# Product-key stage: splitting of probabilities, expert numbers and input normalisation on GpSimd; their transpose behind the next tile's spread

## Chip, core and metric

The kernel runs as one launch on one core of a Trainium2 chip. The metric is device time in microseconds (us), the median of several runs. The engines are named as in the profile: PE (TensorE), DVE (VectorE), ACT (ScalarE), POOL (GpSimd), SP (SyncE).

## The reference, cut to what matters

A two-layer tower on 2048 tokens (4 x 512) of width 128: a token embedding, attention with 8 heads of 16, a product-key feed-forward layer, attention with 8 heads of 64, and a 16-expert layer. The change lies in the product-key layer alone:

```python
q = (x @ Wq + bq).reshape(-1, 8, 128)               # x: the layer-normed h
s1 = einsum('bhc,hnc->bhn', q[..., :64], keys[:, 0]) # 64 keys per half
s2 = einsum('bhc,hnc->bhn', q[..., 64:], keys[:, 1])
s1t, i1 = top_k(s1, 8);  s2t, i2 = top_k(s2, 8)
all_scores = (s1t[..., :, None] + s2t[..., None, :])  # 64 pairs
all_idx = i1[..., :, None] * 64 + i2[..., None, :]
scores, best = top_k(all_scores, 8)
indices = take_along_axis(all_idx, best)             # 64 experts per token
vals = relu(einsum('bd,bhkd->bhk', x, w_down[indices])) * softmax(scores)
out = einsum('bhk,bhkd->bd', vals, w_up[indices])
```

## The kernel before

The stage works on 16 tiles of 128 tokens (`NT = 16`, four tiles to a batch, `TPB = 4`). It gathers nothing. Expert number e = i1*64 + i2 is written as u*32 + v (u in 0..127, v in 0..31), and for each token a dense 128 x 32 table of probabilities is made by matmuls of one-hot rows. Each engine has its own program, written out by hand, and the order within an engine is the order of the code; engines meet at counted semaphores.

For tile t, in the loop `for t in range(NT)` of each engine:

- DVE: `one_hots(t)` makes `one_v` (L888), `w_v` (one-hot rows times the probability, L891) and four pieces of `one_u` (L897) from `uv` and `psp`. Then `ffn_residual(t - 1)` (L910), `half_max(t + 2)` (L822), three `weigh` (L906) with the two halves of `half_index(t + 2)` (L829) and `pair_scores` (L834) between them, then `pair_best` (L840 to L845) and `expert_numbers(t + 2)` (L848 to L881). DVE works out tile t + 2 while it weighs tile t. With every fourth tile `ln_stats` (L653 to L658) is added, and behind `expert_numbers` stands `ln_scale` (L665), which writes `xn`, the normalised input of the next four tiles.
- `expert_numbers` picks the two key numbers of the best pairs (`ext`, `ij`), inverts the sum of exponentials (`pz`), makes the probability `p32`, splits it into two f16 parts (`uvp[:, 2]` and `uvp[:, 3]`), and turns `ij` into u and v (`uvp[:, 0]`, `uvp[:, 1]`) with the help of `jhi`. `drain` lets an engine finish what it has begun before the next instruction.
- PE: `spread(t, 0, 2)`, `scores(t + 3)`, `spread(t, 2, GP)` (all spreads are L1230, into `quad`), `inner(t + 1)` (L1210), `combine(t)` (L1241), `transpose_uvp(t + 2)` (L1199).
- ACT: copies between PSUM and SBUF, `relu_inner` (L521), the expansion of the indices `i8e` (L530), the exponential (L536), and `copy_uvpT(t + 2)` (L545, L546), which writes `uv` and `psp`, at the end of its tile.
- POOL: `weigh_second(t)`, five multiplications that make the other part of `vals` (L395), and with every fourth tile `rstd_step` (L355). In the attention stages POOL normalises the exponentials (L363).

`one_hots(t)` waits for `uvpT_sb`, so for the chain `expert_numbers` -> `transpose_uvp` -> `copy_uvpT` of its tile; `spread(t)` waits for each piece of `one_u`.

Of the kernel before, what the change touches and what calls it, by code (L numbers as in the profile page):

```python
# [13 lines left out]
def tower(nc, x_idx, val_idx, num_rows, mask_idx, event_table, value_table, tok_w1, tok_b1, tok_w2b2,  # L14
# [7 lines left out]
    P = 128  # L22
# [28 lines left out]
    with ExitStack() as ctx:  # L51
# [126 lines left out]
        jhi = sC.sb("jhi", [P, HK], F16)  # L178
# [3 lines left out]
        pz = sC.sb("pz", [P, 2, H])  # L182
# [92 lines left out]
        best, pexp, uvp_rdy = sem("best_ready"), sem("pexp"), sem("uvp_ready")  # L275
        uvpT_ps, uvpT_sb, onehot = sem("uvpT_in_psum"), sem("uvpT_in_sbuf"), sem("onehot_ready")
# [55 lines left out]
        def _(pool):  # L332
# [79 lines left out]
        def _(act):  # L412
# [159 lines left out]
            for t in range(NT):  # L572
# [4 lines left out]
                copy_weights(t, 2, GP)  # L577
                if t + 1 < NT:
# [9 lines left out]
                if t + 2 < NT:  # L588
                    copy_uvpT(t + 2)
# [58 lines left out]
        def _(dve):  # L648
# [189 lines left out]
            def pair_best():  # L838
                for n in range(H):
                    V.max(b8[:, n, :], pair_s[:, n].rearrange("p a b -> p (a b)"))  # L840
                dve.drain()
                V.tensor_tensor(pe_[:], b8[:], b8[:, :, 0:1].to_broadcast([P, H, TOP]),
# [5 lines left out]
            def expert_numbers(t):  # L848
# [14 lines left out]
                V.scalar_tensor_tensor(p32[:].rearrange("p (h k) -> p h k", h=H), pe_[:], P_UNIT,
                                       pz[:, 1].unsqueeze(2).to_broadcast([P, H, TOP]), ALU.mult, ALU.mult)
                dve.drain()
                V.tensor_tensor(ext[:, :, 0:4], ext[:, :, 0:4], ext[:, :, 4:8], ALU.add)
                if t:
                    dve.wait_ge(uvpT_ps, t)
                V.tensor_copy(uvp[:, 2], p32[:].unsqueeze(1).to_broadcast(both))
                dve.drain()  # L870
                V.tensor_tensor(ext[:, :, 0:2], ext[:, :, 0:2], ext[:, :, 2:4], ALU.add)
                V.tensor_tensor(uvp[:, 3], p32[:].unsqueeze(1).to_broadcast(both), uvp[:, 2], ALU.subtract)
                dve.drain()
                V.tensor_tensor(ij[:], ext[:, :, 0], ext[:, :, 1], ALU.add)
                dve.drain()
                V.tensor_scalar(jhi[:], ij[:, 1], float(NV), None, ALU.is_ge)
                dve.drain()
                V.scalar_tensor_tensor(uvp[:, 0], ij[:, 0:1].to_broadcast(both), 2.0,
                                       jhi[:].unsqueeze(1).to_broadcast(both), ALU.mult, ALU.add)
                V.scalar_tensor_tensor(uvp[:, 1], jhi[:].unsqueeze(1).to_broadcast(both), -float(NV),  # L880
                                       ij[:, 1:2].to_broadcast(both), ALU.mult, ALU.add).then_inc(uvp_rdy, 1)  # L881
# [36 lines left out]
            layer_norm(lnC, 0, 0, TPB)  # L918
            dve.wait_ge(consts, 2)
            for t in range(2):  # L920
# [4 lines left out]
                pair_best()  # L925
                expert_numbers(t)

            for t in range(NT):
# [122 lines left out]
        def _(pe):  # L1051
# [371 lines left out]
```

## Time and profile before

| | us |
|---|---|
| median of 3 runs (lowest to highest) | 1368.13 (1366.05 to 1370.78) |
| the profiled execution, its own time | 1377.66 |
| span of its trace, first to last instruction | 1375.9 |
| the 15 tile cycles of the product-key stage, from the first `one_v` (443.1) to the last (846.2) | 403.1 |

A row of the timeline gives start, duration, engine, line, operation, output <- input, shapes and how many instructions are merged in it; in square brackets, the idle time before it and what ended it. An instruction that has been issued and cannot proceed counts as busy, so a long duration can be a wait inside an instruction.

### The profile page before, as it was taken

The numbers are of one execution on the slowest core, as the hardware profiler recorded it, in microseconds if no ns is written. First come the engines' busy times: TensorE is split into PE (matmuls) and PEld (weight loads), VectorE is DVE, ScalarE is ACT, GpSimd is POOL, SyncE is SP. The second block draws the span as 40 slices with busy tenths as digits, with TensorE's granted clock in tenths as the row PEclk, the third lists the DMA queues.
The fourth block names the chain that finished last, engine by engine and source line by source line (L and its number), as shares of the span: only waits on it lengthen the run. The fifth ranks groups of instructions, "written<-read, shape, count | busy, mean of one in ns | idle before, by whom it ended". The sixth has DMA issues, their size and how long they took to land.

```text
span 1375.9 us, 24081 instructions
## 1 busy us (share of the span) xinstructions
PE 1090.5 (79%) x7848; PEld 835.0 (61%) x7848; DVE 1043.6 (76%) x3087; ACT 688.7 (50%) x1457; POOL 483.3 (35%) x402
## 2 busy tenths in 40 slices
PE   2288585785964798788898878789899898969998
PEld 2255454554643778776787778556565565656675
DVE  3577695776928999999999999288586776845587
ACT  1366584665813344333343433177485675825433
POOL 7354372543710243224322434245162442620000
PEclk9789698997987889999999999899999999988999
DMA  3210000000000000000000001200000000000000
GB/s 79 69 72 1 0 0 0 0 0 0 1 31 1 1 2 2 1 2 1 2 1 2 2 1 40 77 1 1 0 0 0 0 0 0 1 1 1 1 8 23
DMA packets 6425, 14.63 MB, mean 11 GB/s; under 512 B 1855, under 2 KB 4482, under 8 KB 5762
## 3 DMA queue, kind: packets, MB, share of 16 engines
q1 hardware_dynamic: 5314, 11.42, 2.4%
q0 software_dynamic: 1024, 2.10, 0.6%
q8 instruction: 49, 0.80, 0.2%
q14 instruction: 38, 0.31, 0.1%
HBM read 12.47 MB, written 1.05 MB: 10 GB/s over the span
## 4 chain that ended last, share of the span: by engine, by line
DVE 34%; issue 31%; PE 24%; POOL 5%; DVEq 3%; ACT 3%; DMA 0%; POOLq 0%; SPq 0%; ACTq 0%
DVE one_u L897 5%; DVE w_v L891 5%; PE quad L1070 4%; DVE a_eT L694 4%; DVE i L829 3%; PE quad L1322 3%; PE bank L1317 3%; PE quad L1082 3%; POOL wu L345 2%; DVE vals L906 2%; DVE m L822 2%; DVE bi L845 2%; POOL a_en L363 1%; DVE one_v L888 1%; DVE a_negmax L681 1%
## 5 line engine op out<-in xcount | busy, mean ns | idle before, releaser
L363 POOL TENSOR_TENSOR a_en<-a_e,a_rrec 128x512 f32<-128x512 f32 x256 | 265.2, 1040 | 302.6 <-DVE a_rrec L688 292.5
L395 POOL TENSOR_TENSOR vals<-relu_in,g_sb 128x512 f32<-128x512 f32 x80 | 145.3, 1844 | 316.3 <-ACT g_sb L554 290.6
L681 DVE TENSOR_REDUCE a_negmax<-bank 128x1 f32<-128x512 f32 x256 | 175.9, 690 | 41.7 <-PE bank L1268 25.3
L427 ACT ACTIVATE a_e<-bank,a_negmax 128x512 f32<-128x512 f32 x256 | 176.0, 688 | 61.9 <-DVE a_negmax L681 51.1
L1070 PE MATMUL quad<-ident,a_en 128*128 128x128 f32 x1024 | 163.9, 284 | 44.0 <-DVE a_eT L694 36.6
L1070 PEld LDWEIGHTS quad<-ident,a_en 128*128 128x128 f32 x1024 | 110.0, 143 | 136.7 <-issue 120.5
L694 DVE TENSOR_TENSOR a_eT<-quad,a_eT 128x512 fp32r<-128x512 f32 x256 | 172.3, 675 | 4.5 <-ACT a_eT L436 4.2
L1082 PE MATMUL quad<-a_eT,a_v 128*128 128x512 f32 x512 | 174.2, 431 | 1.0 <-DVE a_eT L694 0.9
L436 ACT CAST a_eT<-quad 128x512 fp32r<-128x512 f32 x256 | 147.8, 577 | 15.2 <-PE quad L1070 15.2
L1210 PE MATMUL bank<-xnT,wd 128*128 128x128 f32 x1024 | 129.1, 286 | 4.9 <-ACT relu_in L521 4.9
L1210 PEld LDWEIGHTS bank<-xnT,wd 128*128 128x128 f32 x1024 | 123.2, 197 | 8.7 <-ACT relu_in L521 7.8
L1230 PE MATMUL quad<-w_v,one_u 128*128 128x64 f16 x2048 | 79.1, 201 | 57.0 <-DVE one_u L897 36.3
L1241 PE MATMUL bank<-wu,vals 128*128 128x128 f32 x1024 | 118.6, 277 | 6.1 <-issue 6.1
L1241 PEld LDWEIGHTS bank<-wu,vals 128*128 128x128 f32 x1024 | 117.1, 194 | 6.3 <-issue 6.3
L1230 PEld LDWEIGHTS quad<-w_v,one_u 128*128 128x128 f16 x2048 | 72.7, 103 | 70.2 <-DVE one_u L897 41.6
L521 ACT ACTIVATE relu_in<-bank 128x512 f32<-128x512 f32 x128 | 74.8, 597 | 37.4 <-PE bank L1210 37.4
L897 DVE TENSOR_TENSOR one_u<-iota_u,uv 128x2048 f16<-128x2048 f16 x64 | 92.5, 1506 | 0.0
L1268 PE MATMUL bank<-a_kT,a_qT 128*128 128x512 f32 x256 | 81.3, 404 | 9.6 <-DVE a_v L971 6.9
L1322 PEld LDWEIGHTS quad<-wu,hidT 128*128 128x128 f32 x512 | 66.7, 192 | 31.6 <-issue 27.2
L1082 PEld LDWEIGHTS quad<-a_eT,a_v 128*128 128x128 f32 x512 | 79.6, 190 | 5.9 <-DVE a_eT L694 2.4
L625 ACT ACTIVATE hidT<-bank,b1e 128x512 f32<-128x512 f32 x64 | 44.0, 687 | 62.4 <-PE bank L1317 62.1
L891 DVE TENSOR_TENSOR w_v<-one_v,psp 128x8192 f16<-128x8192 f16 x16 | 72.0, 4498 | 1.2
(207 smaller groups left out, 1818.5 us busy)
## 6 DMA issues: line engine op xcount, KB each, us to landing
wd<-in_pk_down SPq DMA_DIRECT2D x1, 2048.0 KB, 8.2
wu<-in_pk_up SPq DMA_DIRECT2D x1, 2048.0 KB, 13.2
wu<-in_moe_w SPq DMA_DIRECT2D x2, 1024.0 KB
out<-h SPq DMA_DIRECT2D x4, 256.0 KB, 2.3
wd<-in_num_rows SPq DMA_DIRECT2D x1, 512.0 KB
vals<-in_pk_wqT SPq DMA_DIRECT2D x1, 512.0 KB
vals<-in_pk_keys SPq DMA_DIRECT2D x1, 512.0 KB
wd<-in_a_wq SPq DMA_DIRECT2D x1, 512.0 KB
```

The lines of the kernel that those rows point to most:

```text
L363: nc.gpsimd.tensor_tensor(m.en[:, s % 3, :], m.e[:, s % 3, :], m.rrec[:, s % 4:s % 4 + 1].to_broadcast([P, S]), ALU.mult).then_inc(a.nr, 1)
L395: nc.gpsimd.tensor_tensor(*weigh_args(t, c, k, g_sb[:, slot, :])).then_inc(vals_pool, 1)
L427: nc.scalar.activation(m.e[:, s % 3, :], bank[LOGITS[s % 3]][:, :], ACT.Exp, bias=m.negmax[:, s % 4:s % 4 + 1], accum_out=m.rowsum[:, s % ...
L436: nc.scalar.copy(m.eT[:, hd % 2, 0, :, j * P:(j + 1) * P], bank[2 + s % 2].rearrange("p (c n) -> p c n", c=TPB)).then_inc(a.hi, 1)
L681: V.tensor_reduce(m.negmax[:, s % 4:s % 4 + 1], bank[LOGITS[s % 3]][:, :], AX.X, ALU.max, negate=True).then_inc(a.mx, 1)
L694: V.tensor_tensor(part[:, 1], bank[2 + s % 2].rearrange("p (c n) -> p c n", c=TPB), part[:, 0].bitcast(F32), ALU.subtract).then_inc(a.lo, 1)
L897: V.tensor_tensor(one_u[:, c * n:(c + 1) * n], iota_u[:].unsqueeze(1).to_broadcast([P, n, NU, 2]), token_pairs(uv[:, t % 2, 0, c * GT:(c + ...
L1070: last = tp(bank[2 + s % 2][:, c * P:(c + 1) * P], m.en[:, s % 3, c * P:(c + 1) * P], ident[:])
L1082: last = mm(bank[4 + g % 2], m.v[:, c, hd, :], m.eT[:, hd % 2, part, c, :], start=(hd % a.group == 0 and c == 0 and part == 0), stop=(hd % ...
L1210: last = mm(bank[g % 2][:, q * P:(q + 1) * P], wd[:, IG * g + q, :], xnT_tile(t), start=True, stop=True)
L1230: made = mm(quad[:, 2 * (c % 2) + i // half_pair, cols], one_u[:, pair // 2, :, pair % 2], w_v[:, pair // 2, k, :, :, pair % 2].rearrange( ...
L1241: last = mm(bank[6][:, 0:D], vals[:, v, :], wu[:, v, :], start=(v == 0), stop=(v == NV - 1))
```

## The change

- DVE's `expert_numbers` loses seven instructions: `p32`, the two parts of its split, `jhi`, the two for u and v, and (with every fourth tile) `ln_scale`. It gains one small one, `pz[:, 2] = P_UNIT / sum`. The additions of `ext` stay, each still behind a drain. It now signals `z_rdy` and `ij_rdy`.
- POOL gets a function of its own, `expert_numbers(t)`, with seven instructions and four drains, behind `weigh_second(t - 2)`; and `normalise_xn`, four instructions, with every fourth tile.
- The doubling of the first index goes into ACT's expansion of the indices (a multiplication by 2 or 1 in place of a copy).
- PE transposes `uvp` of tile t + 1 between `spread(t, 2, GP)` and `inner(t + 1)`, not tile t + 2 behind `combine(t)`; ACT's `copy_uvpT` moves likewise, ahead of `relu_inner(t + 1, 0, 2)`.

```diff
+            def expert_numbers(t):                         # POOL
+                both = [P, 2, HK]
+                pool.wait_ge(z_rdy, t + 1)
+                nc.gpsimd.tensor_tensor(p32[:].rearrange("p (h k) -> p h k", h=H), pe_[:],
+                                        pz[:, 2].unsqueeze(2).to_broadcast([P, H, TOP]), ALU.mult).then_inc(p_done, 1)
+                pool.drain()
+                if t:
+                    pool.wait_ge(uvpT_ps, t)
+                nc.gpsimd.tensor_copy(uvp[:, 2], p32[:].unsqueeze(1).to_broadcast(both))
+                pool.drain()
+                nc.gpsimd.tensor_tensor(uvp[:, 3], p32[:].unsqueeze(1).to_broadcast(both), uvp[:, 2], ALU.subtract)
+                pool.wait_ge(ij_rdy, t + 1)
+                nc.gpsimd.tensor_scalar(jhi[:, 0], ij[:, 1], float(NV), None, ALU.is_ge)
+                nc.gpsimd.tensor_scalar(jhi[:, 1], ij[:, 1], float(NV), float(NV), ALU.is_ge, ALU.mult)
+                pool.drain()
+                nc.gpsimd.tensor_tensor(uvp[:, 0], ij[:, 0:1].to_broadcast(both), jhi[:, 0:1].to_broadcast(both), ALU.add)
+                nc.gpsimd.tensor_tensor(uvp[:, 1], ij[:, 1:2].to_broadcast(both), jhi[:, 1:2].to_broadcast(both), ALU.subtract)
+                pool.drain()
+                nc.gpsimd.engine_nop().then_inc(uvp_rdy, 1)
...
             for t in range(NT):
                 weigh_second(t)
                 if t % TPB == 0 and t // TPB + 1 < B:
                     rstd_step(lnC, t // TPB + 1, TPB)
+                    normalise_xn(t // TPB + 1)
+                if t + 2 < NT:
+                    expert_numbers(t + 2)
...
-                    last = nc.scalar.copy(i8e[:, s], i8[:, :, s, :].rearrange("p h a -> p a h")
-                                          .unsqueeze(3).to_broadcast([P, TOP, H, TOP]))
+                    last = nc.scalar.mul(i8e[:, s], i8[:, :, s, :].rearrange("p h a -> p a h")
+                                         .unsqueeze(3).to_broadcast([P, TOP, H, TOP]), 2.0 - s)
...
                 spread(t, 2, GP)
+                if 2 <= t + 1 < NT:
+                    transpose_uvp(t + 1)
                 if t + 1 < NT:
                     inner(t + 1, t + 3 if t + 3 < NT else None)
                 combine(t)
-                if t + 2 < NT:
-                    transpose_uvp(t + 2)
```

DVE, the end of one tile and the head of the next, before (`bab`, `pz`, `ext`, `ij` and `uvp` are steps of `expert_numbers`):

```order
L857 TENSOR_TENSOR ext<-bab,iota 128x1024
L859 RECIPROCAL pz<-pz 128x8
L862 TENSOR_TENSOR ext<-ext,i8e 128x1024
L863 SCALAR_TENSOR_TENSOR p<-pe_,pz 128x64
L866 TENSOR_TENSOR ext<-ext 128x2x256
L869 CAST uvp<-p 128x128
L871 TENSOR_TENSOR ext<-ext 128x2x128
L872 TENSOR_TENSOR uvp<-p,uvp 128x128
L874 TENSOR_TENSOR ij<-ext 128x128
L876 TENSOR_SCALAR jhi<-ij 128x64
L878 SCALAR_TENSOR_TENSOR uvp<-ij,jhi 128x128
L888 TENSOR_TENSOR one_v<-iota_u,uv 128x2048
```

The same place of DVE in the changed kernel:

```order
L895 TENSOR_TENSOR ext<-bab,iota 128x1024
L899 RECIPROCAL pz<-pz 128x8
L901 TENSOR_SCALAR pz<-pz 128x8
L903 TENSOR_TENSOR ext<-ext,i8e 128x1024
L905 TENSOR_TENSOR ext<-ext 128x2x256
L907 TENSOR_TENSOR ext<-ext 128x2x128
L911 TENSOR_TENSOR ij<-ext 128x128
L918 TENSOR_TENSOR one_v<-iota_u,uv 128x2048
L921 TENSOR_TENSOR w_v<-one_v,psp 128x8192
```

The instructions that write `p`, `jhi` and `uvp` are gone from between the additions, and `one_v` follows `ij` directly. (L880, the second that writes `uvp` from `jhi`, stood behind L878 and is gone too.)

POOL in the changed kernel, from one tile's five weighings to the next tile's; before, the weighings followed each other with nothing between:

```order
L396 TENSOR_TENSOR vals<-relu_in,g_sb 128x64x8 x5
L401 TENSOR_TENSOR p<-pe_,pz 128x64
L406 CAST uvp<-p 128x128
L408 TENSOR_TENSOR uvp<-p,uvp 128x128
L410 TENSOR_SCALAR jhi<-ij 128x64
L411 TENSOR_SCALAR jhi<-ij 128x64
L413 TENSOR_TENSOR uvp<-ij,jhi 128x128
L414 TENSOR_TENSOR uvp<-ij,jhi 128x128
L416 ISA
```

Seven small instructions have come between, of 64 or 128 elements a partition, and the last is the signal `uvp_rdy`.

PE, one tile from its second half of the spread on, before (L1230 spread, L1210 inner, L1241 combine, L1199 the transposes of `uvp`):

```order
L1230 MATMUL quad<-w_v,one_u 128x64 x64
L1210 MATMUL bank<-xnT,wd 128x128 x32
L1241 MATMUL bank<-wu,vals 128x128 x32
L1199 MATMUL bank<-ident,uvp 128x128 x4
L1230 MATMUL quad<-w_v,one_u 128x64 x64
```

The same in the changed kernel:

```order
L1257 MATMUL quad<-w_v,one_u 128x64 x64
L1226 MATMUL bank<-ident,uvp 128x128 x4
L1237 MATMUL bank<-xnT,wd 128x128 x32
L1268 MATMUL bank<-wu,vals 128x128 x32
L1257 MATMUL quad<-w_v,one_u 128x64 x64
```

The four transposes have moved from behind `combine` to ahead of `inner`, and are those of a tile one lower.

## Rows read from the trace of the kernel before

**Rows 1.** The page: span, and DVE in 40 slices (tenths busy).

```profile
span 1375.9 us, 24081 instructions
DVE  3577695776928999999999999288586776845587
```

**Rows 2.** Two ordinary tiles: stretch, length, busy PE, PEld, DVE, ACT, POOL, PE clock.

```profile
524.50:551.60 27.10, 23.11 (x279) 21.04 (x278) 26.14 (x100) 10.92 (x23) 8.75 (x5) 1.00 0.01 2
583.10:610.30 27.20, 24.09 (x264) 20.88 (x264) 26.24 (x101) 10.77 (x23) 9.24 (x5) 0.87 0.01 2
```

**Rows 3.** Waits from 497 to 805 us (11 tiles): total, times, longest.

```profile
PE quad L1230 <- DVE one_u L897: 22.4, 11, 3.0
```

**Rows 4.** Timeline of DVE, the end of one tile's expert numbers.

```profile
521.46 0.69 DVE L862 TENSOR_TENSOR ext<-ext,i8e 128x1024 f16<-128x1024 f16 x1
522.06 0.22 DVE L863 SCALAR_TENSOR_TENSOR p<-pe_,pz 128x64 f32<-128x64 f32 x1
522.36 0.42 DVE L866 TENSOR_TENSOR ext<-ext 128x512 f16<-128x512 f16 x1
...
522.99 0.29 DVE L871 TENSOR_TENSOR ext<-ext 128x256 f16<-128x256 f16 x1
...
523.56 0.23 DVE L874 TENSOR_TENSOR ij<-ext 128x128 f16<-128x128 f16 x1
...
524.53 1.22 DVE L888 TENSOR_TENSOR one_v<-iota_u,uv 128x2048 f16<-128x2048 f16 x1
```

**Rows 5.** Timeline of DVE, the normalisation of a batch's input.

```profile
582.11 1.11 DVE L665 TENSOR_SCALAR xn<-h,mv,rstd 128x128 f32<-128x128 f32 x4
583.13 1.22 DVE L888 TENSOR_TENSOR one_v<-iota_u,uv 128x2048 f16<-128x2048 f16 x1
```

**Rows 6.** Timeline of DVE: second and third `one_u`, then third and fourth.

```profile
531.30 2.35 DVE L897 TENSOR_TENSOR one_u<-iota_u,uv 128x2048 f16<-128x2048 f16 x2
532.44 3.66 DVE L897 TENSOR_TENSOR one_u<-iota_u,uv 128x2048 f16<-128x2048 f16 x2
```

**Rows 7.** Timeline of POOL, same place; then L395 by its line (min/median/max ns).

```profile
533.29 1.72 POOL L395 TENSOR_TENSOR vals<-relu_in,g_sb 128x512 f32<-128x512 f32 x1 [15.49 <-ACT g_sb L554]
...
L395 POOL TENSOR_TENSOR vals<-relu_in,g_sb x80: 1472/1567/5675, 452.6 to 869.5; 128x512 f32<-128x512 f32 x80
```

**Rows 8.** `w_v`: groups of 497 to 805 us, then the last tile's timelines, DVE and POOL.

```profile
L891 DVE TENSOR_TENSOR w_v<-one_v,psp 128x8192 f16<-128x8192 f16 x11 | 48.7, 4425 | 0.8
...
847.55 5.58 DVE L891 TENSOR_TENSOR w_v<-one_v,psp 128x8192 f16<-128x8192 f16 x1
...
846.35 2.50 POOL L395 TENSOR_TENSOR vals<-relu_in,g_sb 128x512 f32<-128x512 f32 x1
...
848.81 5.67 POOL L395 TENSOR_TENSOR vals<-relu_in,g_sb 128x512 f32<-128x512 f32 x1
```

**Rows 9.** POOL's groups by form: busy us, mean ns, idle before.

```profile
L363 POOL TENSOR_TENSOR a_en<-a_e,a_rrec 128x512 f32<-128x512 f32 x256 | 265.2, 1040 | 302.6 <-DVE a_rrec L688 292.5 <-PE quad L1070 9.8
L373 POOL TENSOR_TENSOR st<-st,phalf 128x32 f32<-128x32 f32 x4 | 21.8, 5438 | 56.6 <-DVE st L764 56.6
L355 POOL TENSOR_TENSOR rstd<-veps,mhalf 128x4 f32<-128x4 f32 x16 | 16.6, 1039 | 56.5 <-DVE veps L658 56.4
...
L386 POOL CAST ident<-ident 128x128 f16<-128x128 f32 x1 | 0.3, 290 | 0.0
...
L1416 POOL MEMSET const-float32-1.0<- 128x1 f32 x1 | 0.1, 99 | 0.0
```

**Rows 10.** Timeline of PE in one tile: transposes, first spread, last spread, inner.

```profile
529.44 0.39 PE L1199 MATMUL bank<-ident,uvp 128*128 128x128 f16 x4
531.44 2.28 PE L1230 MATMUL quad<-w_v,one_u 128*128 128x64 f16 x64 [1.62 <-DVE one_u L897]
...
539.31 1.13 PE L1230 MATMUL quad<-w_v,one_u 128*128 128x64 f16 x32 [1.31 <-DVE vals L906]
540.27 3.96 PE L1210 MATMUL bank<-xnT,wd 128*128 128x128 f32 x32
```

More of the change, by code:

```diff
@@ L177, in tower @@
         ij = sC.sb("ij", [P, 2, HK], F16)
-        jhi = sC.sb("jhi", [P, HK], F16)
+        jhi = sC.sb("jhi", [P, 2, HK], F16)
         uvp = sC.sb("uvp", [P, 4, 2, HK], F16)
@@ L395, in weigh_second, with normalise_xn @@
                     nc.gpsimd.tensor_tensor(*weigh_args(t, c, k, g_sb[:, slot, :])).then_inc(vals_pool, 1)
+            def expert_numbers(t):
[17 more added lines that the diff above has]
+                nc.gpsimd.engine_nop().then_inc(uvp_rdy, 1)
+            def normalise_xn(i):
+                if i:
+                    pool.wait_ge(lnC.ps, i * TPB)
+                pool.drain()
+                for j in range(TPB):
+                    last = nc.gpsimd.tensor_scalar(xn[:, j, :], h_tile(i * TPB + j), mv[:, j, 0:1], rstd[:, j:j + 1],
+                                                   ALU.subtract, ALU.mult)
+                last.then_inc(lnC.xn, 1)
             rstd_step(lnC, 0, TPB)
+            normalise_xn(0)
+            expert_numbers(0)
+            expert_numbers(1)
             for t in range(NT):
@@ L836, in pair_scores, with pair_best @@
                 dve.drain()
-            def pair_best():
+            def pair_best(t):
                 for n in range(H):
@@ L858, in expert_numbers @@
                                 iota8[:].unsqueeze(1).to_broadcast([P, 2, TOP, HK]), ALU.is_equal)
+                if t:
+                    dve.wait_ge(p_done, t)
                 V.reciprocal(pz[:, 1], pz[:, 0])
                 dve.drain()
+                V.tensor_scalar(pz[:, 2], pz[:, 1], P_UNIT, None, ALU.mult).then_inc(z_rdy, 1)
                 dve.wait_ge(i8e_rdy, t + 1)
                 V.tensor_tensor(ext[:], ext[:], i8e[:].rearrange("p s a h k -> p s a (h k)"), ALU.mult)
[L863 to L864 removed]
                 dve.drain()
                 V.tensor_tensor(ext[:, :, 0:4], ext[:, :, 0:4], ext[:, :, 4:8], ALU.add)
[L867 to L869 removed]
                 dve.drain()
                 V.tensor_tensor(ext[:, :, 0:2], ext[:, :, 0:2], ext[:, :, 2:4], ALU.add)
[L872 removed]
                 dve.drain()
[L874 to L881, printed above, removed]
+                if t:
+                    dve.wait_ge(uvp_rdy, t)
+                V.tensor_tensor(ij[:], ext[:, :, 0], ext[:, :, 1], ALU.add).then_inc(ij_rdy, 1)
             def token_pairs(row, n, values):
@@ L924, in _ @@
                 pair_scores()
-                pair_best()
+                pair_best(t)
                 expert_numbers(t)
@@ L945, in _ @@
                 if ahead:
-                    pair_best()
+                    pair_best(t + 2)
                     expert_numbers(t + 2)
-                if t % TPB == 0 and t // TPB + 1 < B:
-                    dve.wait_ge(lnC.ps, t + TPB)
-                    ln_scale(lnC, t // TPB + 1, t + TPB, TPB)
             ffn_residual(NT - 1)
@@ L1254, in _ @@
                 spread(t, 2, GP)
+                if 2 <= t + 1 < NT:
+                    transpose_uvp(t + 1)
                 if t + 1 < NT:
```

14 lines of the change are left out of this document (8 added, 6 removed).

## The prediction, made before the changed kernel ran

> **What bounds the kernel now.** I read the page first. In its forty slices DVE stands at nine tenths in every slice of the stage that the change touches, and nowhere else for long [rows 1]. Then the busy time by stretch over two ordinary tile cycles of 27.1 and 27.2 us: DVE is busy for 26.1 and 26.2 us of them, PE for 23.1 and 24.1, ACT and POOL for 11 and 9 [rows 2]. The 1 us that DVE lacks is its dozen drains of about 0.08 us each, not waits for others. The waits say the same from PE's side: in eleven tiles PE waits 22.4 us, 2.0 a tile, for the first `one_u` before its spread [rows 3]. So the stage runs at DVE's pace; a microsecond taken from DVE in each tile shortens each cycle by as much until PE's wait is used up. A tile at the lower mean clock (0.87 of full speed) has 1 us more of PE work than one at 1.00 [rows 2], which leaves such a tile less than the mean. In the tile that I follow PE waits 1.62 us [rows 10].
>
> **What leaves DVE.** The end of the expert numbers, before: `ext` times `i8e` from 521.46 to 522.15, `one_v` of the next tile at 524.53 [rows 4]. After: a drain of 0.08 (L863 ends at 522.28, L866 starts at 522.36), addition 0.42, drain, addition 0.29, drain, `ij` 0.23, together 522.15 + 3 x 0.08 + 0.94 = 523.33; with no drain before it the next instruction starts some 0.08 earlier, as L863 does in front of L862's end. `one_v` at 523.25 instead of 524.53 is 1.28 us. The added scaling of `pz` costs what L863 now costs there, 522.28 - 522.15 = 0.13. Net 1.15 us a tile, and 16 tiles have it (14 in the loop, 2 ahead of it, where DVE is also the engine in the chain): 18.3 us. The normalisation of `xn` stands in the loop three times and delays `one_v` by 583.13 - 582.11 = 1.02 us each [rows 5]: 3.1 us. Gross gain 21.4 us.
>
> **What comes back as collision.** POOL's new instructions are small, and POOL is busy for only 9 of 27 us [rows 2], so its own time is no bound. But the fourth `one_u` shows a price. Two undisturbed `one_u` take 2.35 us, 1.13 and then 1.22; the third and fourth take 3.66 [rows 6], 1.31 longer, while one of POOL's weighings (at least 1.47 alone) begins at 533.29 and lasts 1.72 [rows 7]. In the last tile `w_v` takes 5.58 us instead of 4.43, while the weighing recorded from 846.35 to 848.85 is under way, and the next weighing, from 848.81, lasts 5.67 [rows 8]. The two engines take turns by whole instructions: each `one_u` or `w_v` waits for POOL's instruction and that one for DVE's. What DVE loses to a POOL instruction of duration d is d - 0.16 if it follows directly (1.31 for 1.47) and d - 0.32 behind a drain (1.15 for 1.47), since the drain and the hand-over are covered.
>
> The Trainium skill (SBUF — State Buffer, Who interferes with whom) states it as a rule that speaks against this change: the port pair that both engines use is an exclusive lock, held for the whole instruction, and a DVE instruction with two SBUF inputs contends with a POOL instruction that reads SBUF. By that rule taken whole the sum would be 1381, by no collision at all 1347 (both below); the turn-taking above agrees with it, save that the hand-over covers a part.
>
> How long are the seven? The trace has no such small ones on POOL. From below: one column 0.10, a cast of 128 elements 0.29; from above for two operands: 1.04 for 512 elements [rows 9]. I take 0.15 as fixed part and the rest in proportion: two operands of 128 elements 0.15 + 0.89/4 = 0.37, of 64 elements 0.26, a cast 0.29, one operand of 64 elements 0.22. Now in turn:
> - `p32` and the first half of the split meet an addition behind a drain: 0.26 and 0.29 are under 0.32, no loss. The second half: 0.37 - 0.32 = 0.05.
> - `jhi` waits for `ij` and gets its turn behind `one_v`, ahead of `w_v` (drained): 0. The second `jhi` behind `w_v`: 0.22 - 0.16 = 0.06. u and v behind the first and second `one_u`: 0.21 each.
>
> That is 0.05 for 16 tiles and 0.48 for 15 (tile 0's fall beside searches): 8.0 us. The weighing that now delays the fourth `one_u` still does, once. `xn` on POOL lies beside the searches of `pair_best`; I put 0.1 for each of three, and 0.2 for the first `xn`, which is on the path and gets a drain: 0.5 in all. Net 21.4 - 8.0 - 0.5 = 12.9 us.
>
> **What is moved at no cost.** `uvp` is ready some 9 us after `one_v` starts, for PE's transposes behind the last spread, 539.31 + 1.13 = 540.44, 16 us after `one_v` [rows 10]: 7 us of cover; without it the delay falls on `inner`, then on PE's wait. The transposes (0.39 us) are on PE as before [rows 10]. ACT copies them while PE makes the first `inner` group. The queue behind POOL's new wait for `ij` is the weighings, due 8.75 us after `one_v` (533.29 against 524.53); without that cover they would delay `combine`. In ACT's expansion a multiplication by a constant replaces a copy. PE's wait of 1.62 goes to about 0.9, and stays a wait.
>
> **The sum.** 1377.66 for the profiled execution less 12.9 is 1364.8; the median of the runs is 0.7% below that execution, so 1368.1 - 12.8 = 1355.
>
> **Rivals.**
> - *POOL's fixed part is large.* The power on 4 columns takes 1.04 us and on 32 columns 5.44 [rows 9]: 0.157 a column and 0.41 fixed. With 0.41 in each two-operand instruction: 0.57 for 128 elements, 0.49 for 64. Losses 0.17 + 0.25 + 0.09 + 0.41 + 0.41 = 1.3 a tile, 20.5 us; 21.4 - 20.5 - 0.5 is nothing, 1368. Against it: the cast's 0.29 in all.
> - *No cover at the hand-over (slower).* The 0.16 and 0.32 come from long instructions. If DVE pays each short one whole, 0.26 + 0.29 + 0.37 + 0.22 + 0.22 + 0.37 + 0.37 = 2.1 a tile, 16 times 33.6 us, against 21.4 - 0.5: 12.7 slower, 1381. Its place is between `ext` and the third `one_u`; it decides from 1.3 us of loss a tile on. Against it: in both measured collisions DVE lost less than POOL's duration. The rule of the Trainium skill (SBUF — State Buffer, Who interferes with whom), that the loser fully blocks, is this rival if taken to the letter.
> - *The small ones slip past.* They find DVE in drains and cost nothing: 21.4 gained, 1347. PE's wait of 1.62 would still cover 1.33 a tile.
> - *POOL's first weighing slides behind the fourth `one_u`*, if u and v come late: the 1.3 us of today's collision go too, 14 times 1.1 us more, 1340. Against it: u and v should be through by 9 us.
>
> **Chances.** The forecast 0.53, with 1350 to 1362 as its own range (fixed part 0.10 to 0.30); large fixed part 0.17; whole price 0.13; no collision 0.12; weighing slides 0.05. A difference under 0.3% (4 us) can't be told from none here. Faster 0.53 + 0.12 + 0.05 = 0.70; same 0.17; slower 0.13. The range from 1345 to 1370 holds the forecast, no collision and the large fixed part, 0.82.
>
> **What the profile after would show.** DVE: `one_v` directly behind `ij`; between L903 and L918 of the changed kernel about 1.9 us against 3.07 now. `w_v` about 4.4, the first three `one_u` of a tile together about 4.0 instead of 3.5, the fourth still 2.5. POOL: two-operand instructions of 128 elements at 0.37 without their waits. Cycles of 26.4 instead of 27.1. PE still waits for `one_u`, not for `uvp`. I am wrong if POOL's small instructions last 0.5 us or more on their own, if one of them costs the additions a turn each, or if PE's wait for `one_u` vanishes and that for the transposes grows.

## The result, and the profile after

| | before | after |
|---|---|---|
| median of 10 runs each (lowest to highest), us | 1368.81 (1366.05 to 1370.78) | 1364.61 (1363.32 to 1366.76) |
| the profiled execution, its own time | 1377.66 | 1364.92 |
| span of its trace | 1375.9 | 1363.1 |

The ratio is 0.9973, with a 95% interval of 0.9964 to 0.9982: 4.2 us came off, and not 12.9. The time lies inside the range that was given, and the gain is a third of the forecast.

The two spans can't be compared as they stand. The trace of before has an embedding at its front, which the change doesn't touch, that ends 10 to 12 us later than in the other traces of this case. So I compare the stretch from the end of the first attention to the last `combine`: 499.6 us before, 495.4 after. That is 4.3 less, and agrees with the medians. The page of after, its span and DVE in 40 slices, answers to [rows 1]:

```profile
span 1363.1 us, 24162 instructions
DVE  4697685976828999999999997387585876844587
```

DVE is the full engine of the stage, as before. Two ordinary tiles by stretch (stretch, length, busy PE, PEld, DVE, ACT, POOL, PE clock), against [rows 2]:

```profile
517.40:543.90 26.50, 22.14 (x269) 19.94 (x268) 25.68 (x95) 10.86 (x23) 18.85 (x12) 1.00 0.01 1
...
543.90:570.40 26.50, 22.39 (x246) 18.73 (x245) 25.83 (x97) 9.93 (x22) 21.22 (x14) 0.87 0.01 2
```

POOL shows 19 to 21 us busy instead of 9. Most of that is not work: an instruction that waits for its turn counts as busy. The timeline of POOL from one tile's end to its weighings:

```profile
516.85 0.43 POOL L408 TENSOR_TENSOR uvp<-p,uvp 128x128 f16<-128x128 f32 x1
517.45 1.28 POOL L410 TENSOR_SCALAR jhi<-ij 128x64 f16<-128x64 f16 x1 [0.17 <-DVE ij L911]
518.70 4.59 POOL L411 TENSOR_SCALAR jhi<-ij 128x64 f16<-128x64 f16 x1
523.43 1.02 POOL L413 TENSOR_TENSOR uvp<-ij,jhi 128x128 f16<-128x128 f16 x1
524.41 1.40 POOL L414 TENSOR_TENSOR uvp<-ij,jhi 128x128 f16<-128x128 f16 x1
526.07 7.65 POOL L396 TENSOR_TENSOR vals<-relu_in,g_sb 128x512 f32<-128x512 f32 x4 [0.25 <-ACT g_sb L590]
```

And DVE's, the end of the expert numbers and the one-hots, against [rows 4] and [rows 6]:

```profile
515.37 0.68 DVE L903 TENSOR_TENSOR ext<-ext,i8e 128x1024 f16<-128x1024 f16 x1
516.13 0.42 DVE L905 TENSOR_TENSOR ext<-ext 128x512 f16<-128x512 f16 x1
516.63 0.29 DVE L907 TENSOR_TENSOR ext<-ext 128x256 f16<-128x256 f16 x1
517.00 0.36 DVE L911 TENSOR_TENSOR ij<-ext 128x128 f16<-128x128 f16 x1
517.28 1.21 DVE L918 TENSOR_TENSOR one_v<-iota_u,uv 128x2048 f16<-128x2048 f16 x1
...
518.57 4.42 DVE L921 TENSOR_TENSOR w_v<-one_v,psp 128x8192 f16<-128x8192 f16 x1
522.91 3.99 DVE L927 TENSOR_TENSOR one_u<-iota_u,uv 128x2048 f16<-128x2048 f16 x3
```

The first `jhi` stands behind `one_v`, the second (4.59) behind `w_v`, u behind the first `one_u` and v behind the second: the queueing that was forecast, instruction by instruction. From L903 to L918 it is 1.91 us, and was 3.07. The first three `one_u` take 3.99. So the ordinary tile did what the prediction says, and the gain was lost at the ends of the stage and in single tiles. The stretches of the stage, all from the starts of instructions in the two traces:

| stretch | before | after | difference | foreseen |
|---|---|---|---|---|
| power for `rstd` to the first transposition of `xn` | 2.31 | 7.16 | +4.85 | +0.2 |
| from there to tile 0's sum (`pz`) | 17.94 | 17.59 | -0.35 | 0 |
| from there to the first `one_v` | 17.77 | 16.71 | -1.06 | -2.2 |
| first `one_v` to that of tile 14 | 388.76 | 379.88 | -8.9 | -11.4 |
| tile 14 to tile 15 | 14.34 | 16.48 | +2.1 | +0.5 |
| tile 15's `one_v` to the end of its `combine` | 33.85 | 32.82 | -1.0 | 0 |
| sum | | | -4.3 | -12.9 |

More than half of what is missing lies in the first line. POOL's timeline there, after and then before:

```profile
394.13 1.02 POOL L356 TENSOR_TENSOR rstd<-veps,mhalf 128x4 f32<-128x4 f32 x1 [10.96 <-DVE veps L694]
398.00 3.14 POOL L423 TENSOR_SCALAR xn<-h,mv,rstd 128x128 f32<-128x128 f32 x4 [2.85 <-issue]
```

```profile
405.08 1.01 POOL L355 TENSOR_TENSOR rstd<-veps,mhalf 128x4 f32<-128x4 f32 x1 [10.94 <-DVE veps L658]
```

The power ends at 395.15 and the first `xn` starts at 398.00. In between stands only a drain, POOL waits for nothing that the profile shows ("issue"), and in the loop the same drain costs 0.15 to 0.25. Then `xn` takes 3.14 us for four, 0.78 each, where DVE took 1.12 for four:

```profile
406.12 1.12 DVE L665 TENSOR_SCALAR xn<-h,mv,rstd 128x128 f32<-128x128 f32 x4 [1.13 <-POOL rstd L355]
```

The cycles of the loop, from `one_v` to `one_v`, starting with tile 0:

```
before 28.42 25.77 27.25 27.07 31.52 27.14 27.43 27.16 30.80 27.20 27.07 27.25 27.07 27.60
after  29.29 25.87 26.52 26.49 29.14 26.50 26.49 27.84 29.15 26.81 26.36 25.90 26.50 27.01
```

Tiles 0 and 7 became longer (tile 1 hardly, by 0.10; tile 14, not in this list, stands in the table). Tile 0 lost 0.87 where it should have gained. The chain that ended last shows it going from u and v (L413 and the drain L415 behind them) by the signal L416 into PE's transposes, and PE's timeline shows the wait:

```profile
441.75 1.02 POOL uvp L413
442.77 1.37 POOLq L415
444.14 0.12 issue
444.25 0.02 POOLq L416
...
444.32 0.61 PE bank L1226 x4
```

```profile
444.32 0.61 PE L1226 MATMUL bank<-ident,uvp 128*128 128x128 f16 x4 [13.74 <-POOLq L416]
444.72 2.50 PE L1257 MATMUL quad<-w_v,one_u 128*128 128x64 f16 x43
```

Tile 1's transposes are made ahead of the loop, so they stand before tile 0's first spread. There the 9 us that `uvp` needs behind `one_v` have no cover. The spread starts 9.12 us after `one_v`, in tiles 1 to 14 6.9 to 7.0, and DVE then waits 1.51 us for its second half at L936. In tile 7 it is `pair_s`, DVE and then POOL:

```profile
644.69 2.00 DVE L870 TENSOR_TENSOR pair_s<-m 128x512 f32<-128x512 f32 x1
```

```profile
643.11 3.03 POOL L396 TENSOR_TENSOR vals<-relu_in,g_sb 128x512 f32<-128x512 f32 x2 [2.27 <-ACT g_sb L593]
```

`pair_s` takes 0.67 us in most tiles. Here it meets the fifth weighing and takes 1.33 longer. This is a third place of collision, which the prediction did not look at.

In tile 14 the next `one_v` waits for `psp` and then meets a weighing:

```profile
831.96 2.55 DVE L918 TENSOR_TENSOR one_v<-iota_u,uv 128x2048 f16<-128x2048 f16 x1 [1.23 <-ACT psp L582]
```

This tile has no searches between its one-hots and the next, so the transposes behind the second spread come too late for it.

### The profile page after: what moved, and what is told of

The parts are those of the page before. It is cut to its first block, busy times and chain, and to the rows that moved or that the text cites. A ratio compares the mean times of both kernels' runs of the same rounds, so it can differ in the third digit from the quotient of the medians.

```text
span 1363.1 us, 24162 instructions
## 1 busy us (share of the span) xinstructions
PE 1091.6 (80%) x7848; PEld 835.8 (61%) x7848; DVE 1032.9 (76%) x2991; ACT 689.3 (51%) x1457; POOL 643.4 (47%) x530
## 4 chain that ended last, share of the span: by engine, by line
issue 32%; DVE 31%; PE 25%; POOL 6%; DVEq 3%; ACT 2%; POOLq 1%; DMA 0%; ACTq 0%; SPq 0%
DVE one_u L927 6%; DVE w_v L921 5%; PE quad L1349 4%; PE quad L1097 4%; PE bank L1344 4%; DVE a_eT L730 4%; DVE i L865 3%; PE quad L1109 3%; POOL wu L346 2%; DVE vals L936 2%; DVE m L858 2%; DVE bi L883 2%; POOL a_en L364 1%; DVEq L920 1%; DVE a_negmax L717 1%
## 5 line engine op out<-in xcount | busy, mean ns | idle before, releaser
L396 POOL TENSOR_TENSOR vals<-relu_in,g_sb 128x512 f32<-128x512 f32 x80 | 141.3, 1792 | 40.4 <-ACT g_sb L590 21.3
L927 DVE TENSOR_TENSOR one_u<-iota_u,uv 128x2048 f16<-128x2048 f16 x64 | 97.4, 1580 | 0.0
L1295 PE MATMUL bank<-a_kT,a_qT 128*128 128x512 f32 x256 | 84.8, 419 | 9.3 <-DVE a_v L998 6.9
L590 ACT COPY g_sb<-quad 128x512 f32<-128x512 f32 x16 | 9.4, 587 | 138.9 <-PE quad L1257 138.9
```

The source lines that it names most:

```text
L396: nc.gpsimd.tensor_tensor(*weigh_args(t, c, k, g_sb[:, slot, :])).then_inc(vals_pool, 1)
L927: V.tensor_tensor(one_u[:, c * n:(c + 1) * n], iota_u[:].unsqueeze(1).to_broadcast([P, n, NU, 2]), token_pairs(uv[:, t % 2, 0, c * GT:(c + ...
```

## The experiments

Each ratio is to the kernel before, run on the same chip, with its 95% interval. "Stage" is the stretch from the end of the first attention to the last `combine` (before 499.6, after 495.4). It comes from one trace, and is free of what varies in the rest of the kernel. It varies by itself too. In which tiles a weighing meets `pair_s` differs from trace to trace, and each such meeting is worth up to 1.3 us. And ahead of the power for `rstd`, where no edit below reaches, it takes 24.5 to 24.8 us in ten of the fourteen traces and 26.1 to 26.2 in the other four; this is said where it matters.

**The first xn back on DVE.**

```diff
             rstd_step(lnC, 0, TPB)
-            normalise_xn(0)
...
-            ln_stats(lnC, 0, TPB)
+            layer_norm(lnC, 0, 0, TPB)
```

> The changed kernel with the normalisation of the first four tiles back on VectorE, ahead of the stage; all else as changed. Theory A (the start ate the gain: from the first power on GpSimd to the first transposition of xn takes 7.16 us, 2.31 before): the four normalisations on GpSimd (0.8 us each) and 2.7 us of silence ahead of the first go off the path, 4.8 us faster than the changed kernel, about 1360, ratio to before 0.9935. The 2.7 us silence, if it belongs to GpSimd's first instruction of this kind, turns up ahead of a later one (jhi or xn of the second batch), where nobody waits. Theory B (the start only shifts a wait that DVE or TensorE has there anyway, for the load of the weights or the first inner products): under 1 us, about 1364.

Measured: 1363.15 us, 0.9961 (0.9945 to 0.9977), stage 495.9, so no shorter than that of the changed kernel. The start is back at 2.31 us, but 3.06 are lost between `pz` and the first `one_v`. The silence has moved behind the next drain of POOL, that after `p32`:

```profile
416.56 0.67 POOL L401 TENSOR_TENSOR p<-pe_,pz 128x64 f32<-128x64 f32 x1 [20.67 <-DVE pz L900]
420.01 0.29 POOL L406 CAST uvp<-p 128x128 f16<-128x128 f32 x1 [2.78 <-issue]
```

From there it goes by tile 0's transposes to PE and so to ACT's copies; DVE waits 4.19 us for ACT's exponential in tile 1 (0.67 in the changed kernel). The other 1.8 us went in the loop: tile 1 takes 28.05 us instead of 25.87, as its weighings now meet the fourth `one_u` (2.53) and `pair_s` (1.87), and others changed by up to 1.3 either way. So the 2.8 us hang neither on `xn` nor on the power. They hang on POOL's first drain in this part of the program, or on a first instruction of a kind.

**A tensor_scalar of POOL ahead of time.**

```diff
             nc.gpsimd.memset(ones_r[:].bitcast(F32), 1.0).then_inc(consts, 1)
+            nc.gpsimd.tensor_scalar(p32[:], ident[:, 0:HK], mhalf[:, 0:1], phalf[:, 0:1],
+                                    ALU.subtract, ALU.mult)
```

> The changed kernel with one extra tensor_scalar of the same kind on GpSimd, 12 us before the first normalisation, where GpSimd idles; its output is overwritten. Theory A1 (the 2.7 us between the end of the first power and the first normalisation are paid by the first instruction of that kind): the silence moves ahead of the extra one, the start is 2.7 us shorter, about 1362. Theory A2 (the silence is the drain behind the power, or belongs to switching from the power to another kind): it stays, 1364.6, though later switches from power to normalisation (0.2 us) speak against it.

Measured: 1364.38 us, 0.9972 (0.9959 to 0.9985), stage 495.9. From power to transposition it is 7.14 instead of 7.16. A first instruction of its kind is not the cause. The edit lies ahead of the stage, so the loop also shows how much a trace varies by itself: against the changed kernel tile 4 takes 0.56 us more, tile 7 1.35 less and tile 12 1.32 more, as `pair_s` meets the fifth weighing in other tiles.

**A drain of POOL ahead of time.**

```diff
             nc.gpsimd.memset(ones_r[:].bitcast(F32), 1.0).then_inc(consts, 1)
+            pool.drain()
```

> The changed kernel with one more drain on GpSimd, right behind the last memset ahead of the stage, where GpSimd then idles for 11 us. The silence of 2.7 us stood behind the first drain of the stage in each run so far: ahead of the first xn (and still there with an extra tensor_scalar before), and behind p32 where DVE made xn. Theory A (it belongs to the first drain after the loops): the silence moves to the idle time, first power to first transposition falls from 7.16 to 4.5 us, median 1362. Theory B (it belongs to the first instructions behind the first power, whatever they are): it stays where it is.

Measured: 1361.17 us, 0.9947 (0.9931 to 0.9964), stage 492.7. POOL at the start of the stage:

```profile
393.31 1.02 POOL L356 TENSOR_TENSOR rstd<-veps,mhalf 128x4 f32<-128x4 f32 x1 [10.84 <-DVE veps L695]
394.55 3.14 POOL L424 TENSOR_SCALAR xn<-h,mv,rstd 128x128 f32<-128x128 f32 x4 [0.22 <-issue]
```

The silence of 2.85 us is 0.22, and the stretch is 4.53. The added drain itself ends 2.7 us behind the last `memset`, while POOL has nothing to do. That POOL's first drain behind its loops costs 2.7 us once is shown. It is not the first of the program: one at its start (L338) took 0.45 us and does not spare it. What the engine does in the 2.7 us is not shown, and stays open.

**Tile 1's transposes in the loop.**

```diff
-                if 2 <= t + 1 < NT:
+                if t + 1 < NT:
                     transpose_uvp(t + 1)
...
             scores(2, 1)
-            transpose_uvp(1)
```

(Likewise for `copy_uvpT` on ACT, and PE's wait for it in `scores` is adapted.)

> The changed kernel with tile 1's transposes (and ScalarE's copy of them) moved from ahead of the loop to their regular place behind tile 0's second spread, so that no spread waits for tile 1's numbers from GpSimd. Theory A (in tile 0 the first spread starts 9.1 us after one_v instead of 6.9, since TensorE is held by the transposes of numbers that GpSimd finishes behind w_v, and DVE then waits 2.6 us for g): tile 0's cycle falls from 29.3 to about 27, 2 us or more faster, about 1362. Theory B (tile 0 is set by its longer list on DVE, collisions with the power and the normalisation on GpSimd): cycle 29, 1364.6.

Measured: 1365.79 us, 0.9982 (0.9971 to 0.9993), stage 498.0. Tile 0 goes from 29.29 to 26.46 as expected. Tiles 1 to 3 go from 25.87, 26.52 and 26.49 to 27.83, 27.73 and 27.53: `pair_s` now falls onto the fifth weighing there, and in tile 1 the weighing meets the fourth `one_u` again. The cause of the loss in tile 0 is shown, but removing it alone gained nothing. The median of `pair_s` over the tiles, in ns (lowest, median, highest), in this kernel and in the changed one:

```profile
L869 DVE TENSOR_TENSOR pair_s<-m x16: 670/905/1990, 413.1 to 810.2; 128x512 f32<-128x512 f32 x16
```

```profile
L870 DVE TENSOR_TENSOR pair_s<-m x16: 669/675/2005, 412.4 to 807.3; 128x512 f32<-128x512 f32 x16
```

**The weighings behind the fourth one_u.** The one-line edit, in `weigh_second`:

```diff
                         pool.wait_ge(relu_rdy, (t + 1) * NG)
+                        pool.wait_ge(onehot, (t + 1) * GP)
```

> The changed kernel, but GpSimd's first weighing of a tile also waits until all four pieces of one_u are made. Theory A (DVE and GpSimd take turns by whole instructions, and the fourth one_u pays 1.3 us for the first weighing in 12 of 16 tiles): the fourth one_u falls from 2.5 to 1.2 us, an ordinary cycle from 26.5 to 25.2, and GpSimd's last weighing comes later by under 1 us; about 12 us faster if TensorE's wait of 1.6 to 2 us a tile covers it, 1352. Theory B (TensorE, or the weighings that combine needs, take over): one_u falls as said and the cycle stays above 26.

Measured: 1353.98 us, 0.9898 (0.9880 to 0.9916), stage 485.4: 10 us less than the changed kernel. An ordinary tile takes 26.12 us instead of 26.50, and not 25.2: the median is near that of theory A, the cycle is above 26 as in theory B. DVE in such a tile:

```profile
576.35 5.13 DVE L928 TENSOR_TENSOR one_u<-iota_u,uv 128x2048 f16<-128x2048 f16 x4
...
588.17 1.61 DVE L871 TENSOR_TENSOR pair_s<-m 128x512 f32<-128x512 f32 x1
```

POOL's five weighings in it:

```profile
581.65 7.58 POOL L397 TENSOR_TENSOR vals<-relu_in,g_sb 128x512 f32<-128x512 f32 x5 [2.39 <-DVE one_u L928]
```

The four `one_u` take 5.13 us; in the changed kernel they take 6.43:

```profile
522.91 6.43 DVE L927 TENSOR_TENSOR one_u<-iota_u,uv 128x2048 f16<-128x2048 f16 x4
```

So 1.30 us a tile come off here, and `pair_s`, at 1.61 us instead of 0.67, takes 0.94 back. This is so in nine of the fourteen tiles with `pair_s`. In tiles 3 and 7, at a granted PE clock of 0.87, `pair_s` is undisturbed and DVE waits 1.0 and 1.1 us for PE's `quad` instead (cycles 26.3 and 26.4). The rest of the gain comes from the tiles with more work on POOL (29.15 to 26.7) and from tile 7 (27.84 to 26.43).

**The same wait in the kernel before.**

> The kernel before the change, with the one added wait: GpSimd's first weighing waits for all four one_u. Nothing of the change is in it. Theory A (most of what the wait gave to the changed kernel, 10.6 us, is the collision and not the change): fourth one_u from 2.5 to 1.2, the power no longer holds veps in two tiles, some of it given back since pair_s now meets the fifth weighing; about 10 us faster than before, 1358, and the changed kernel with the wait (1354) is then 4 us ahead of it, as the change alone is of before. Theory B (the two add up otherwise: in the kernel before, TensorE or the fifth weighing takes over): under 5 us.

Measured: 1362.96 us, 0.9964 (0.9947 to 0.9982), stage 495.5. It gives 5 to 6 us there and not 10 (4.1 by the stages, 5.5 if the 1.4 us that this trace takes longer ahead of the power are left out). `pair_s` meets the fifth weighing in seven of the fourteen tiles and takes 1.4 to 1.6 us there (cycles mostly 26.7). In tiles 1, 5, 7 and 10, at a granted PE clock of 0.82 to 0.87, it is undisturbed, and DVE waits 1.4 to 2.0 us for PE's `quad` instead (cycles 27.2 to 27.8). `pair_s` over all tiles, then DVE in tile 5:

```profile
L835 DVE TENSOR_TENSOR pair_s<-m x16: 670/675/1646, 407.5 to 804.3; 128x512 f32<-128x512 f32 x16
...
586.38 0.69 DVE L907 TENSOR_TENSOR vals<-relu_in,quad 128x512 f32<-128x512 f32 x1 [1.37 <-PE quad L1231]
```

With the wait in both, the change is worth 9 us by the medians (8.6 from the power to the last `combine`), instead of 4. More than half of what the change can give was thus hidden in where the weighings fell.

**u and v ahead of the weighings, behind the one_u.** POOL's `jhi`, u and v stand at the head of the next tile's work and wait for its `one_u` (`pool.wait_ge(onehot, t * GP)`). The kernel also has the weighings' wait for the fourth `one_u` and tile 1's transposes in the loop.

> The changed kernel with that wait, tile 1's transposes in the loop, and GpSimd's jhi, u and v for tile t + 1 also held back until the one_u of tile t are made, ahead of the weighings. Theory A (these four cost DVE 0.54 us a tile by turns with w_v and one_u): the four one_u of a tile take 4.6 us, no contended one; but the weighings end 1.6 us later, the fourth then meets pair_s instead of the fifth, up to 1.3 us; cycle 25.6 to 26.1, median 1346 to 1352. Theory B (TensorE waits for uvp, now ready 13 us after one_v against 15 when it is wanted): cycle over 26.5.

Measured: 1357.68 us, 0.9919 (0.9903 to 0.9936), stage 488.6: 3 us worse than the wait for `one_u` alone. No `one_u` is disturbed any more (the last ends 10.25 us after `one_v`, not 10.76), but the fourth or fifth weighing meets `pair_s` in ten of the fourteen tiles. Even so the loop up to tile 14 is 1.0 us shorter than with the wait alone; the loss lies in tile 14, whose next one-hots come later (18.3 instead of 16.9), and behind the last `one_v` (34.5 instead of 31.7). PE now waits at `inner`, as ACT copies the later `uvp` ahead of `relu_inner`. `pair_s` in this kernel, then PE's waits at `inner` from 490 to 790 us, here and with the wait alone:

```profile
L878 DVE TENSOR_TENSOR pair_s<-m x16: 672/1858/2044, 412.3 to 796.2; 128x512 f32<-128x512 f32 x16
...
PE bank L1245 <- ACT relu_in L566: 21.3, 12, 2.5
...
PE bank L1238 <- ACT relu_in L558: 4.0, 12, 0.5
```

**And the fifth weighing behind pair_s.**

```diff
+                    if n == 4 and t + 2 < NT:
+                        pool.wait_ge(pair_rdy, t + 3)
```

`pair_rdy` is signalled by the instruction that writes `pair_s`. All else is as in the run before.

> As the run before, and GpSimd's fifth weighing also waits until pair_s is written. Theory A (pair_s pays about 1 us for the weighing that is under way): if it is the fifth, the cycle falls by 1 us to 24.8 to 25.2, near TensorE's 24.4 of work, median about 1340 to 1345; if it is the fourth by then, nothing changes from the run before. Theory B (combine waits for the later weighings): spread of the next tile starts later than 6.9 us after one_v and the cycle stays.

Measured: 1356.49 us, 0.9916 (0.9899 to 0.9934), stage 489.0 (1.6 us of it more ahead of the power; from there on it is 1.2 shorter than the run before). `pair_s` meets the fourth weighing instead of the fifth, in seven of the fourteen tiles, and PE waits as long at `inner` as before (23.1 us). With `jhi`, u and v in front the whole queue of POOL is too late, and a wait on its last piece did not mend that.

**Three edits together.** The changed kernel with the weighings' wait, the early drain and the first `xn` on DVE.

> The changed kernel with three edits together: POOL's weighings wait for the fourth one_u (as in e4_weigh_after_one_u), a drain of POOL at its start (as in e5_early_drain), and the first four xn on DVE (as in e1_first_xn_on_dve). Theory: the 2.7 us of silence belong to POOL's first drain after its loops and are paid in idle time here, so DVE's xn gives its 4.85 us back without the 3.06 that it lost behind p32's drain when tried alone. From rstd to the first transposition of xn 2.31 us, from pz to the first one_v 16.7; end of attention to the last combine 485.4 - 4.9 = 480.5; median 1354.0 - 4.9 = 1349. Rival: the silence comes back at whatever drain of POOL follows the power: then 19.8 from pz to one_v, 483.5 and 1352.

Measured: 1353.12 us, 0.9892 (0.9875 to 0.9908), stage 482.1. The start is 2.32 us from power to transposition and 16.66 from `pz` to `one_v`, both as the theory says. The stage became 3.3 shorter than with the wait alone and not 4.9, as 1.4 us more went by ahead of the power; from the power on it is 4.75. The medians of the two kernels differ by 0.9 only. The trace is that of the fastest of this kernel's four executions (1347.46, the others 1352.80 to 1353.99), so the medians don't confirm the 4.75; they don't exclude it either.

**And the fifth weighing behind pair_s.**

> The kernel of e9_wait_drain_first_xn, and POOL's fifth weighing waits until pair_s is written. Theory: in an ordinary cycle of 26.1 us pair_s lost 0.9 to the fifth weighing; with the weighing behind it the cycle is 25.2, 14 times 0.9 = 12 us less, 1337. Rival: the lock only changes places, as in e8_and_pair_wait: pair_s meets the fourth weighing, or the third weigh of DVE the fifth of POOL, and the cycle stays at 26.0 +- 0.3: within 2 us of e9_wait_drain_first_xn. I hold the rival for likelier (0.6).

Measured: 1342.64 us, 0.9811 (0.9795 to 0.9827), stage 475.2. This is the fastest kernel of the case, 25 us ahead of the kernel before (1367.90 in the same round). Against the kernel without this wait it is 10.5 us by the medians and 8.1 by the fourteen cycles of the two traces; 12 were forecast. I had held the rival for likelier, and it was the theory that came true: eight of the fourteen cycles are at 25.2 to 25.3, and `pair_s` is never disturbed. In order: `pair_s` over all tiles, then one tile of DVE, then the same tile of POOL:

```profile
L873 DVE TENSOR_TENSOR pair_s<-m x16: 668/672/678, 408.3 to 787.2; 128x512 f32<-128x512 f32 x16
```

```profile
529.03 0.67 DVE L873 TENSOR_TENSOR pair_s<-m 128x512 f32<-128x512 f32 x1
529.80 0.69 DVE L939 TENSOR_TENSOR vals<-relu_in,quad 128x512 f32<-128x512 f32 x1
530.40 1.10 DVE L879 MAX8 b<-pair_s 128x8 f32<-128x64 f32 x8
```

```profile
522.50 6.09 POOL L400 TENSOR_TENSOR vals<-relu_in,g_sb 128x512 f32<-128x512 f32 x4 [2.39 <-DVE one_u L930]
529.85 1.53 POOL L400 TENSOR_TENSOR vals<-relu_in,g_sb 128x512 f32<-128x512 f32 x1 [1.25 <-DVE pair_s L873]
```

The fifth weighing now runs beside `vals` (which reads `quad`, in PSUM) and the eight searches, and these take their usual 0.69 and 1.10 us. The Trainium skill (SBUF — State Buffer, Who interferes with whom) says that a DVE instruction with two inputs from SBUF contends with a GpSimd instruction that reads SBUF, and one with at most one such input does not, outside the modes in which DVE uses both ports. The rows agree: `pair_s`, `one_u`, `one_v` and `w_v` pay, `vals` and the searches do not.

In the three tiles with scores in which PE's clock is granted at 0.87, the cycle stays at 26.3 to 26.5 (one tile of each kind, and DVE in the slower one; stretch, length, busy PE, PEld, DVE, ACT, POOL, PE clock):

```profile
563.77:589.08 25.31, 21.52 (x265) 19.35 (x264) 24.48 (x95) 10.73 (x23) 18.57 (x13) 1.00 0.01 2
589.08:615.53 26.45, 24.05 (x262) 20.57 (x261) 24.47 (x96) 10.73 (x23) 17.20 (x12) 0.87 0.01 2
...
605.61 0.69 DVE L939 TENSOR_TENSOR vals<-relu_in,quad 128x512 f32<-128x512 f32 x1 [1.14 <-PE quad L1260]
```

DVE's work is the same in both, 24.5 us. PE has 24.05 in the slower one, 2.5 more, and DVE waits 1.14 us for PE's `quad` at its second `weigh`: that tile is no longer at DVE's pace.

**Tile 1's transposes in the loop, once more,** on the kernel with the three edits.

> The kernel of e9_wait_drain_first_xn, with tile 1's transposes moved into the loop as in e3_transpose1_in_loop. Theory: what e3 gave at tile 0 (29.3 to 26.5, -2.8) was given back because pair_s fell onto the fifth weighing in tiles 1 to 3; with the wait for one_u the weighings are late in all tiles anyhow and nothing is left to give back, so -2.8: 1346. Rival: the following tiles give it back again (each 0.5 to 1 longer), and the stage is within 1 us of e9.

Measured: 1351.93 us, 0.9878 (0.9861 to 0.9894), stage 481.8, against 482.1. Tile 0's spread starts at 6.94 again, but its cycle is 28.10 (from 29.26) and tile 8's is 28.02 (from 26.96). The rival is right in its sum. What holds both tiles is `pair_s` once more: in tile 0 it meets the fifth weighing and takes 2.01 us (0.67 when the same move was made without the wait for `one_u`, cycle 26.46), in tile 8 1.74 instead of 0.68. DVE, then POOL, in tile 0:

```profile
451.27 2.01 DVE L870 TENSOR_TENSOR pair_s<-m 128x512 f32<-128x512 f32 x1
...
449.71 3.02 POOL L398 TENSOR_TENSOR vals<-relu_in,g_sb 128x512 f32<-128x512 f32 x2 [2.02 <-ACT g_sb L594]
```

This move on top of the wait for `pair_s`, which would keep the two apart, was not run.

**jhi, u and v left on DVE.**

```diff
                 V.tensor_tensor(ij[:], ext[:, :, 0], ext[:, :, 1], ALU.add).then_inc(ij_rdy, 1)
+                dve.drain()
+                V.tensor_scalar(jhi[:, 0], ij[:, 1], float(NV), None, ALU.is_ge)
+                dve.drain()
+                ...  # u and v as scalar_tensor_tensor, then_inc(uv_rdy, 1)
```

> The changed kernel with jhi, u and v left on DVE, behind ij; only the probabilities, their split and xn on POOL, all else as changed. DVE takes back 0.74 us a tile (from ij at 523.56 to one_v at 524.53 before, against 0.23 for ij alone), and loses nothing more to jhi, u and v (by the three one_u of 3.99 against 3.52 us: 0.47, and 0.13 at ij). Theory, that the small instructions cost what the prediction's turns say: ordinary cycle 26.49 + 0.74 - 0.55 = 26.7, 14 times 0.2 = 3 us more, but tile 0 loses its stall for the transposes of tile 1 (-2.6): the stage within 1.5 us of the changed kernel, 1364 +- 2. Rival, that u and v also cost the queue behind them (the fourth one_u's collision, tile 14): cycles of 26.3 or less and 1360 or less.

Measured: 1364.47 us, 0.9976 (0.9959 to 0.9992), stage 498.7. An ordinary cycle is 26.84 instead of 26.49, and tile 0 falls from 29.29 to 27.92. By its median the half change is worth as much as the whole. By the stage these four instructions on POOL give 3.3 us, but 1.4 of that lie ahead of the power; from the power on it is 1.9, which is some 0.35 a tile less what tile 0 loses by them. The four `one_u`:

```profile
523.47 5.93 DVE L928 TENSOR_TENSOR one_u<-iota_u,uv 128x2048 f16<-128x2048 f16 x4
```

They take 0.50 less than the 6.43 with u and v on POOL: the price of these two and of the second `jhi`, forecast at 0.42 and 0.06.

## Why the prediction was wrong, step by step

- **What bounds the stage: right.** DVE sets the cycle; PE waits for `one_u` as before. PE's wait did not fall from 1.62 to 0.9, though: it is 1.72 in the ordinary tile. The waits of twelve tiles (489 to 796 us), against [rows 3], are below; twelve of the 21, 21.4 us together or 1.8 a tile, stand before the first spread, and the other nine are of 0.2 each before a later piece:

```profile
PE quad L1257 <- DVE one_u L927: 23.5, 21, 2.0
```

- **What leaves DVE: right in the loop.** 3.07 to 1.91 us is 1.16, forecast as 1.15 net of the collision.
- **Collisions of the small instructions: the order right, the sum right by luck.** Their order was as forecast, `w_v` stayed at 4.42, and the three `one_u` took 3.99 against a forecast of 4.0. But alone, a two-operand instruction of 128 elements takes 0.425 us (forecast 0.37) and the two `jhi` 0.38 and 0.43 (0.22 each). By the prediction's own rule, d - 0.16, the second `jhi`, u and v would then cost 0.27 each, 0.8 together. The fourth `one_u` starts only 0.50 later behind the first (526.82 - 522.91 against 3.41 before): 0.04 for `jhi` and 0.23 each for u and v. Durations and cover were both put too low, and the errors cancelled. `ij` pays 0.13, which was expected of none. An ordinary cycle lost 0.58 us (27.07 to 26.49), forecast as 1.15 - 0.53 = 0.62, and the fourth `one_u` still met its weighing.
- **"0.2 for the first xn": the step that failed.** It cost 4.85 us: 2.8 for POOL's first drain and 2.0 for `xn` at 0.78 each (3.14 against DVE's 1.12 for four). The prediction had measured neither on POOL: it priced the three `xn` of the loop as lying beside searches, and this one, with nothing beside it, at hardly more. This term is over half of the 8.6 us that are missing. With both put right, beside the wait for `one_u`, the stage from the power on became 4.75 shorter.
- **"7 us of cover" for the transposes: wrong for one tile.** It was read in the loop and used for all tiles. Tile 1's transposes stand ahead of tile 0's first spread, where `uvp` has no cover, and tile 0 became 0.87 longer where 1.5 less were due (0.62, and 0.92 for its `xn`): 2.4 of what is missing. Tile 15's transposes have less cover too, since tile 14 has no searches (+2.1, forecast +0.5).
- **"2 ahead of it, where DVE is also the engine in the chain": half right.** From `pz` to the first `one_v` 1.06 came off, not 2.2. In tile 1's part DVE waits for ACT's exponential.
- **A third place of collision was not on the list.** The prediction asked which DVE instructions the new POOL instructions meet and what becomes of the weighing at the fourth `one_u`, and not which others the shifted weighings meet. `pair_s` lies close behind the fifth weighing; where the last weighings come late, as in tile 7, it now loses 1.33.
- **Normalising in the loop: about as forecast.** The cycles of tiles 4 and 8 became 2.4 and 1.7 shorter, forecast 1.5 (0.62 and 0.92). In the kernel with the extra `tensor_scalar`, whose loop is the same, it is 1.8 and 1.1.
- **The weighing that slides behind the fourth one_u,** a rival at 0.05, came true in tile 11 by itself (cycle of 25.90; tile 1 had no such meeting before either). Made to happen in every tile by one wait, it was worth 10 us. The rival's price of 1.1 a tile was 1.30 at the `one_u`, and again the meeting with `pair_s` was left out.

## What to carry to other kernels

Moving small work to POOL pays what the turns say, but the same move shifts POOL's long instructions. List each DVE instruction with two SBUF inputs behind the moved ones, and pin POOL's long ones by waits so that they lie beside searches or beside instructions that read PSUM: two such waits, with the first `xn` and the drain put right, turned 4 us into 25. Of these the first wait gave 5 to 6 to the kernel before as well; what the second gives there was not run. A cover that is read in the middle of a loop must be read again for the first and the last tiles. And if a chain gets an engine's first drain after its loops, give that engine a drain earlier, while it is idle.

## What the runs showed of the hardware

- POOL's first drain behind its loops took 2.7 us once, whatever stood behind it (`xn`, or a cast behind `p32`), and cost nothing when it fell into idle time. Later drains cost 0.15 to 0.25, one at the program's start 0.45. The cause is open.
- `xn` on POOL, 128 elements with two scalars by pointer, takes 0.78 us, DVE 0.28: more than two POOL instructions with two operands of the same size (0.425 each).
- A wait that costs an engine nothing can be worth more than the work moved: the wait for `one_u` gave 10 us, the change alone 4. In the fastest kernel POOL is busy for 17 of 25 us, its waits for a turn counted in.
